# The heads' maxima with 128 columns and rows, zero beyond the 16 heads

## The chip, the cores and the metric

The kernel runs on one core of a Trainium2 chip. The metric is the device time of one execution in microseconds, of which less is better. The core has TensorE (matrix products, with a weight load ahead of each), VectorE, ScalarE, GpSimd and the queues that start transfers. In the rows they are PE and PEld, DVE, ACT, POOL and SP.

## The reference

Two sequences of 512 tokens with 128 features attend to 32 context tokens each, with 16 heads of 8 features; the result is added to the input, and a mixture of 32 experts (6 chosen by groups) with a shared expert follows. The part that the change touches is the softmax of the attention:

```python
q = (query @ Wq + bq).reshape(B, Sq, N_HEADS, HEAD).transpose(0, 2, 1, 3)
k = (key @ Wk + bk).reshape(B, Sk, N_HEADS, HEAD).transpose(0, 2, 1, 3)
scores = jnp.einsum('bhqd,bhkd->bhqk', q, k) / np.sqrt(HEAD).astype(np.float32)
attn = jax.nn.softmax(scores, axis=-1)
out = jnp.einsum('bhqk,bhkd->bhqd', attn, v)
```

## The kernel before

The work goes by batch (b = 0, 1) of 512 tokens, and a batch by four tiles t of 128 tokens or by four groups g of 4 heads with 32 keys (128 rows). Each engine runs its own list of instructions in the order in which it stands in the code, and semaphores tie the lists together.

The scores are made twice. First `scores(b, t)` (line 876) makes them roughly, with the tokens of one tile on the partitions and 16 heads x 32 keys on 512 columns. VectorE's `score_max` (line 636) takes the maximum over the keys of each head into `smax`, 16 numbers for each token. TensorE's `turn_max` (line 884) transposes these, four tiles of 128 x 16, into bank b, and ScalarE copies them (lines 509 and 519) to `smax_t`, 16 rows of 512 tokens. Then `shifted_scores(b, g)` makes the scores with high precision and the other way round, the keys of 4 heads on the partitions and 512 tokens on the columns: three products in `wide` (lines 846, 847 and 850, high and low parts of the operands), and a fourth (line 900), accumulated on top, that takes off the maxima. Its stationary operand is `neg_pick_r`, 16 x 128 for each group, -1 where the row is the head of the column and 0 elsewhere. ScalarE's `exps` (line 445) then makes the exponentials, `head_sums` (line 912) multiplies them with the values, VectorE's `attended` (lines 646 and 647) divides, and `turn_tiles` (line 857), `project` (line 921) and `residual` (line 655) follow.

The order on TensorE is written out by hand (lines 1013 to 1128). After `turn_max(0)` and the second batch's query comes a loop over g with `shifted_scores(0, g)` and `scores(1, g)` by turns; then `head_sums(0, ..)`, `turn_max(1)`, and the four `shifted_scores(1, g)` with transposes, the projection and `inject` of batch 0 among them.

On ScalarE the exponentials stand between copies of expert weights (`weights_high`, line 469). On VectorE the maxima and `attended` stand between subtractions that make the weights' low parts (`resident_low`, line 717). GpSimd (POOL) first sets constants, `neg_pick` last (lines 329 and 330); then it waits for the keys and masks them (`kblk_hi`, line 339); later it fills the table `pick` (lines 367 and 369) and makes low parts of weights too (`late_low`, line 400). Later still, VectorE's `scaled` (line 608) makes the normalised tokens `yn`, the router runs on VectorE, and the experts run on TensorE, with `spread` (line 973, 96 rows) and `turn_scores` (line 933, 32 rows) as the other products with fewer than 128 rows.

Of the kernel before, what the change touches and what calls it, by code (L numbers as in the profile page):

```python
# [23 lines left out]
F32R = mybir.dt.float32r  # L24
# [5 lines left out]
P = 128  # L30
B = 2
SEQ = 512
TPB = SEQ // P
T = B * SEQ
HEADS, HD, KEYS = 16, 8, 32
HPG = P // KEYS
HG = HEADS // HPG
# [40 lines left out]
def xattn_moe(nc, x_tok, small_in, weights_in, route_rows, out_t):  # L78
    ctx = ExitStack()
    with ctx:  # L80
        def sb(name, shape, dt=F32):
            return ctx.enter_context(nc.sbuf_tensor(name, shape, dt))

        def sem(name):
            return ctx.enter_context(nc.semaphore(name))
# [11 lines left out]
        def part(name):  # L97
            return small[:, SMALL_AT[name][0]:SMALL_AT[name][1]]
# [6 lines left out]
        ident = sb("ident", [P, P])  # L105
        ident_bf = sb("ident_bf", [P, P], BF16)
        head_of_row = sb("head_of_row", [P, HEADS])
        local_head = sb("local_head", [P, HPG, HD])
        neg_pick = sb("neg_pick", [HEADS, HG, P])
        neg_pick_r = sb("neg_pick_r", [HEADS, HG, P], F32R)  # L110
        pick = sb("pick", [PARTS * EXPERTS, PAIRS * P], BF16)


# [13 lines left out]
        xn_lo = sb("xn_lo", [P, T], F32R)  # L127
        q_hi = sb("q_hi", [P, T], F32R)
        q_lo = sb("q_lo", [P, T], F32R)
        smax = sb("smax", [P, B * TPB, HEADS])  # L130
        smax_t = sb("smax_t", [HEADS, T], F32R)
        rden = sb("rden", [P, B * TPB, HG, HPG])
        att_t = sb("att_t", [P, T])

# [40 lines left out]
        h = [sb(f"h{b}", [P, SEQ]) for b in range(B)]  # L175
# [4 lines left out]
        bank = [ctx.enter_context(nc.psum_tensor(f"bank{i}", [P, SEQ], F32)) for i in range(8)]  # L180
# [13 lines left out]
        ident_set = sem("ident_set")  # L194
        heads_set = sem("heads_set")
        neg_pick_set = sem("neg_pick_set")
        pads_set = sem("pads_set")
        pick_set = sem("pick_set")
        xb_ready = sem("xb_ready")
# [8 lines left out]
        smax_t_ready = sem("smax_t_ready")  # L208
# [38 lines left out]
        smax_t_done = sem("smax_t_done")  # L247
# [25 lines left out]
        def row(tensor, b):  # L273
            return tensor[:, b * SEQ:(b + 1) * SEQ]
# [29 lines left out]
        def _(pool):  # L304
            steps = [0]

            def step(ins):
# [23 lines left out]
                                    in_=neg_pick[:].rearrange("p g (h k) -> p g h k", h=HPG),  # L331
                                    compare_op=ALU.is_equal, fill=0.0, base=0,
                                    pattern=[[-HPG, HG], [-1, HPG], [0, KEYS]],
                                    channel_multiplier=1).then_inc(neg_pick_set, 1)

            pool.wait_ge(heads_set, 1)
            pool.wait_ge(k_hi_ready, 1)
# [86 lines left out]
        def _(act):  # L424
# [8 lines left out]
            def evacuate(dst, src, wait, n, ready):  # L433
                act.wait_ge(wait, n)
                nc.scalar.activation(dst, src, ACT.Copy).then_inc(ready, 1)

            def query(b):

                act.wait_ge(q_done, b + 1)
                nc.scalar.activation(row(q_hi, b), bank[2 + b][:], ACT.Identity,  # L440
                                     bias=part("bq")).then_inc(q_hi_ready, 1)
# [21 lines left out]
            def weights_high(*pairs):  # L463

                for pair in pairs:
                    if pair in W_CUTS:
                        act.wait_ge(w_in[W_CUTS.index(pair)], 16)
                    at = pair * W_PAIR
                    nc.scalar.activation(w_hi[pair][:], raw_w[:, at:at + split_width(pair)],  # L469
                                         ACT.Copy).then_inc(w_hi_ready, 1)  # L470
# [35 lines left out]
            load_table(ACT.Exp)  # L506
            evacuate(row(xn_hi, 1), bank[1][:], xn_t_done, 2, xn_hi_ready)
            weights_high(0)
            evacuate(row(smax_t, 0), bank[0][0:HEADS, :], smax_t_done, 1, smax_t_ready)
            query(1)  # L510
            exps(0, 0)
            weights_high(1)
# [3 lines left out]
            weights_high(3)  # L516
            exps(0, 3)
            weights_high(4, 5)
            evacuate(row(smax_t, 1), bank[1][0:HEADS, :], smax_t_done, 2, smax_t_ready)
            weights_high(6, 7)  # L520
            exps(1, 0)
            evacuate(row(att_t, 0), bank[2][:], att_t_done, 1, att_t_ready)
# [56 lines left out]
        def _(dve):  # L579
# [52 lines left out]

            def score_max(b, t):
                i = b * TPB + t
                dve.wait_ge(score_done, i + 1)
                nc.vector.tensor_reduce(out=smax[:, i], in_=bank[6 + t % 2][:].rearrange("p (h k) -> p h k", k=KEYS),
                                        op=ALU.max, axis=AXIS_X).then_inc(smax_ready, 1)

            def attended(b, half):
# [133 lines left out]
            for t in range(TPB):  # L773
                score_max(0, t)
# [3 lines left out]
                                    ALU.subtract).then_inc(small_hi_ready, 1)  # L778
            resident_low(0)
            score_max(1, 0)  # L780
            score_max(1, 1)
            query_low(1)
            score_max(1, 2)
# [38 lines left out]
            for n in range(AHEAD, AHEAD + 2 * B):  # L822
                b = n % B
# [10 lines left out]
            for n in range(AHEAD + 2 * B, UNITS):  # L834
                pair, b = n // B, n % B
# [6 lines left out]
        def _(pe):  # L842
# [36 lines left out]
            def turn_max(b):  # L879
                pe.wait_ge(xn_lo_ready, b + 1)  # L880
                for t in range(TPB):
                    i = b * TPB + t
                    pe.wait_ge(smax_ready, i + 1)
                    last = nc.tensor.transpose(bank[b][0:HEADS, t * P:(t + 1) * P], smax[:, i], ident[:])
                last.then_inc(smax_t_done, 1)

            def shifted_scores(b, g):
# [135 lines left out]
            for b in range(B):  # L1023
                last = nc.tensor.matmul(v_ps[:, b * P:(b + 1) * P], part("ctx4T")[:, b * P:(b + 1) * P],
                                        part("wv"), start=True, stop=True)
# [8 lines left out]
            scores(0, 3)  # L1034
            keep_warm(bank[4], 2)
            turn_max(0)
            query(1)
            pe.wait_ge(neg_pick_set, 1)
            for g in range(HG):
                shifted_scores(0, g)  # L1040
                scores(1, g)
            head_sums(0, (0, 1))
            turn_max(1)
            head_sums(0, (2, 3))
            shifted_scores(1, 0)
# [45 lines left out]
            for n in range(AHEAD, AHEAD + 2 * B):  # L1091
                pair, b = n // B, n % B
# [18 lines left out]
            for n in range(AHEAD + 2 * B, UNITS):  # L1111
                pair, b = n // B, n % B
# [57 lines left out]
```

## Time and profile before

| | |
|---|---|
| median of 2 runs | 140.49 us (140.21 to 140.77) |
| the profiled execution | 140.21 us |
| its span, first to last instruction | 138.5 us |
| busy in the span: TensorE products | 123.8 us (89%) |
| busy: weight loads, VectorE, ScalarE, GpSimd | 84.6, 90.9, 70.7, 83.0 us |
| mean granted TensorE clock | 0.975 of full speed |

An engine's busy time is a sum over stages with different limits; products on TensorE are pipelined, so that busy time there overlaps from one product to the next. The chain of waits tells which work set the end: it is followed back from the last instruction, at each step to what released it. "issue" is time in which an engine waited for nothing that the profile shows. Line numbers are those of the kernel before.

### The profile page before, as it was taken

The numbers are of one execution on the slowest core, as the hardware profiler recorded it, in microseconds if no ns is written. First come the engines' busy times: TensorE is split into PE (matmuls) and PEld (weight loads), VectorE is DVE, ScalarE is ACT, GpSimd is POOL, SyncE is SP. The second block draws the span as 40 slices with busy tenths as digits, with TensorE's granted clock in tenths as the row PEclk, the third lists the DMA queues.
The fourth block names the chain that finished last, engine by engine and source line by source line (L and its number), as shares of the span: only waits on it lengthen the run. The fifth ranks groups of instructions, "written<-read, shape, count | busy, mean of one in ns | idle before, by whom it ended". The sixth has DMA issues, their size and how long they took to land.

```text
span 138.5 us, 1754 instructions
## 1 busy us (share of the span) xinstructions
PE 123.8 (89%) x551; PEld 84.6 (61%) x551; DVE 90.9 (66%) x225; ACT 70.7 (51%) x127; POOL 83.0 (60%) x88
## 2 busy tenths in 40 slices
PE   5749899999999692899778999999999999999991
PEld 2234355966977571556446667677777777777760
DVE  0499965936599989348998466646565656565670
ACT  4105566657968631878333655554535454545511
POOL 6365999659696667327533588836565555555520
PEclk9986999999999999779999999999999999999999
DMA  4997000000000000000000000000000000000004
GB/s 117 395 428 338 0 0 0 5 2 0 0 0 0 2 2 0 5 0 0 0 0 0 2 0 0 5 0 0 0 0 0 0 5 0 0 0 0 2 0 151
DMA packets 1305, 5.06 MB, mean 37 GB/s; under 512 B 144, under 2 KB 144, under 8 KB 1168
## 3 DMA queue, kind: packets, MB, share of 16 engines
q1 hardware_dynamic: 1152, 4.39, 8.0%
q10 hardware_dynamic: 144, 0.56, 1.3%
q8 instruction: 4, 0.07, 0.2%
q14 instruction: 5, 0.04, 0.1%
HBM read 4.42 MB, written 0.52 MB: 36 GB/s over the span
## 4 chain that ended last, share of the span: by engine, by line
PE 59%; DVE 25%; ACT 6%; issue 4%; DMA 3%; POOL 1%; DVEq 0%; ACTq 0%; POOLq 0%
PE bank L846 15%; PE bank L850 15%; PE bank L847 14%; PE bank L973 5%; DVE routes L608 4%; DMA routes<-x_tok_dram 3%; DVE yn L608 3%; PE bank L912 2%; PE bank L900 2%; DVE h L746 2%; DVE stats L598 2%; DVE w_lo L717 2%; PE bank L876 2%; ACT L461 2%; DVE raw_w L731 1%
## 5 line engine op out<-in xcount | busy, mean ns | idle before, releaser
L377 POOL TENSOR_TENSOR q_lo<-h,q_hi 128x512 fp32r<-128x512 f32 x30 | 39.1, 1307 | 28.3 <-ACT q_hi L493 28.2
L476 ACT ACTIVATE act_g<-bank 128x512 f32<-128x512 f32 x34 | 20.1, 596 | 29.6 <-PE bank L850 28.7
L846 PE MATMUL bank<-yn_hi,w_hi 128*128 128x512 f32 x68 | 32.3, 475 | 1.8 <-DVE raw_w L731 1.8
L731 DVE TENSOR_TENSOR raw_w<-bank,act_g 128x512 f32<-128x512 f32 x28 | 19.3, 690 | 19.6 <-PE bank L850 19.2
L746 DVE TENSOR_TENSOR h<-bank,raw_w 128x512 f32<-128x512 f32 x32 | 22.1, 690 | 7.8 <-PE bank L973 5.8
L850 PE MATMUL bank<-yn_lo,w_hi 128*128 128x512 f32 x68 | 27.1, 399 | 0.0
L847 PE MATMUL bank<-yn_hi,w_lo 128*128 128x512 f32 x68 | 27.1, 398 | 0.0
L493 ACT ACTIVATE q_hi<-h 128x512 fp32r<-128x512 f32 x30 | 18.8, 627 | 7.9 <-DVE h L746 7.5
L846 PEld LDWEIGHTS bank<-yn_hi,w_hi 128*128 128x128 f32 x68 | 13.1, 193 | 4.9 <-DVE raw_w L731 2.9
L850 PEld LDWEIGHTS bank<-yn_lo,w_hi 128*128 128x128 f32 x68 | 12.9, 190 | 3.1
L846 PE MATMUL bank<-q_hi,w_hi 128*128 128x512 f32 x32 | 14.5, 453 | 0.0
L847 PEld LDWEIGHTS bank<-yn_hi,w_lo 128*128 128x128 f32 x68 | 13.0, 192 | 2.2
L400 POOL TENSOR_TENSOR w_lo<-raw_w,w_hi 128x384 fp32r<-128x384 f32 (+1 forms) x11 | 11.2, 1044 | 3.9 <-ACT w_hi L469 2.6
L973 PE MATMUL bank<-comb_t,pick 96*128 96x512 bf16 x32 | 12.8, 399 | 0.2
L850 PE MATMUL bank<-q_lo,w_hi 128*128 128x512 f32 x32 | 12.8, 400 | 0.0
L847 PE MATMUL bank<-q_hi,w_lo 128*128 128x512 f32 x32 | 12.5, 390 | 0.0
L385 POOL TENSOR_TENSOR raw_w<-raw_w,act_g 128x512 f32<-128x512 f32 x6 | 7.7, 1287 | 5.0 <-ACT raw_w L482 4.3
L973 PEld LDWEIGHTS bank<-comb_t,pick 96*128 96x128 bf16 x32 | 3.1, 98 | 9.5 <-issue 7.5
L461 ACT ACT_TABLE_LOAD x6 | 7.7, 1283 | 1.3 <-PEq L1162 1.2
L469 ACT ACTIVATE w_hi<-raw_w 128x384 fp32r<-128x384 f32 (+1 forms) x17 | 8.0, 506 | 0.0
L912 PEld LDWEIGHTS bank<-v_ext,routes 128*128 128x128 f32 x64 | 7.7, 192 | 0.1
L912 PE MATMUL bank<-v_ext,routes 128*128 128x36 f32 x64 | 7.6, 272 | 0.0
(133 smaller groups left out, 186.7 us busy)
## 6 DMA issues: line engine op xcount, KB each, us to landing
raw_w<-weights_dram SPq DMA_DIRECT2D x2, 576.0 KB, 6.2
raw_w<-weights_dram SPq DMA_DIRECT2D x1, 1152.0 KB, 10.6
raw_w<-weights_dram SPq DMA_DIRECT2D x1, 960.0 KB, 8.5
small<-small_dram ACTq DMA_DIRECT2D x1, 545.0 KB, 4.5
routes<-x_tok_dram SPq DMA_DIRECT2D x2, 256.0 KB, 4.5
out_t_dram<-att_t SPq DMA_DIRECT2D x2, 256.0 KB, 2.1
```

The lines of the kernel that those rows point to most:

```text
L377: nc.gpsimd.tensor_tensor(h_lo[j][:], (src or h[j])[:], h_hi[j][:].bitcast(F32), ALU.subtract).then_inc(h_lo_ready, 1)
L400: nc.gpsimd.tensor_tensor(w_lo[pair][:], raw_w[:, pair * W_PAIR:pair * W_PAIR + n], w_hi[pair][:].bitcast(F32), ALU.subtract).then_inc(lat ...
L461: nc.scalar.activation(act_scratch[:], eps_col[:], func).then_inc(table, 1)
L476: nc.scalar.activation(act_g[j][:], bank[2 + b][:], ACT.Silu).then_inc(silu_ready, 1)
L493: nc.scalar.activation(h_hi[j][:], src[:], ACT.Copy).then_inc(h_hi_ready, 1)
L731: nc.vector.tensor_tensor(gu[at][:], bank[4 + b][:], act_g[j][:], ALU.mult).then_inc(gu_ready, 1)
L746: nc.vector.tensor_tensor(h[j][:], route, gu[at][:], ALU.mult).then_inc(h_ready, 1)
L846: nc.tensor.matmul(out, lhs_t[0], rhs[0], start=start, stop=False)
L847: nc.tensor.matmul(out, lhs_t[1], rhs[0], start=False, stop=False)
L850: return nc.tensor.matmul(out, lhs_t[0], rhs[1], start=False, stop=stop)
L912: last = nc.tensor.matmul((bank[2 + b] if t < 2 else bank[b])[:, at:at + VE_W], probs[:, b, g, t * P:(t + 1) * P], v_ext[:, b, g], start=T ...
L973: nc.tensor.matmul(bank[6 + b][:], pick[:, bass.ds((pair - 1) * P, P)], row(comb_t, b), start=True, stop=True).then_inc(spread_done, 1)
```

## The change

The tensors of the maxima get 128 columns or rows in place of 16. `smax` holds 128 columns for each tile, zeroed once by a new memset on GpSimd behind `neg_pick` and ahead of the masking of the keys; VectorE writes the first 16 columns and waits once for the memset. The transposes have 128 stationary columns, ScalarE copies 128 rows, and line 900 multiplies 128 rows, of which 112 are zero in both operands.

```diff
-        neg_pick = sb("neg_pick", [HEADS, HG, P])
-        neg_pick_r = sb("neg_pick_r", [HEADS, HG, P], F32R)
+        neg_pick = sb("neg_pick", [P, HG, P])
+        neg_pick_r = sb("neg_pick_r", [P, HG, P], F32R)
-        smax = sb("smax", [P, B * TPB, HEADS])
-        smax_t = sb("smax_t", [HEADS, T], F32R)
+        smax = sb("smax", [P, B * TPB, P])
+        smax_t = sb("smax_t", [P, T], F32R)
+        smax_set = sem("smax_set")
                                     channel_multiplier=1).then_inc(neg_pick_set, 1)
+            nc.gpsimd.memset(smax[:], 0.0).then_inc(smax_set, 1)
-            evacuate(row(smax_t, 0), bank[0][0:HEADS, :], smax_t_done, 1, smax_t_ready)
+            evacuate(row(smax_t, 0), bank[0][:], smax_t_done, 1, smax_t_ready)
-            evacuate(row(smax_t, 1), bank[1][0:HEADS, :], smax_t_done, 2, smax_t_ready)
+            evacuate(row(smax_t, 1), bank[1][:], smax_t_done, 2, smax_t_ready)
             def score_max(b, t):
                 i = b * TPB + t
+                if i == 0:
+                    dve.wait_ge(smax_set, 1)
                 dve.wait_ge(score_done, i + 1)
-                nc.vector.tensor_reduce(out=smax[:, i], in_=bank[6 + t % 2][:].rearrange("p (h k) -> p h k", k=KEYS),
+                nc.vector.tensor_reduce(out=smax[:, i, 0:HEADS], in_=bank[6 + t % 2][:].rearrange("p (h k) -> p h k", k=KEYS),
-                    last = nc.tensor.transpose(bank[b][0:HEADS, t * P:(t + 1) * P], smax[:, i], ident[:])
+                    last = nc.tensor.transpose(bank[b][:, t * P:(t + 1) * P], smax[:, i], ident[:])
```

## Rows read from the trace of the kernel before

**Rows 1.** Chain of waits, 18 to 34 us: start us, us, what.
```profile
18.73 0.24 PE bank L850
18.96 0.42 PE bank L900
19.38 0.43 PE bank L876
19.81 0.23 PE bank L846
...
26.18 0.44 PE bank L884 x4
...
29.52 0.59 PE bank L857 x4
...
31.23 1.09 PE bank L921 x8
...
33.01 0.43 PE bank L900
...
33.47 0.60 ACT routes L445
```

**Rows 2.** Chain of waits, behind 34 us.
```profile
39.37 2.51 DVE w_lo L717 x2
...
50.83 4.01 DVE yn L608 x4
...
57.63 0.43 PE bank L847
...
79.27 0.25 PE bank L973
```

**Rows 3.** Timeline of weight loads: start us, us, engine line op out<-in [idle before <-releaser].
```profile
18.42 0.19 PEld L850 LDWEIGHTS bank<-q_lo,kblk_hi 128*128 128x128 f32 x1
18.89 0.18 PEld L900 LDWEIGHTS bank<-smax_t,neg_pick_r 16*128 16x128 f32 x1 [0.28 <-issue]
...
25.90 0.42 PEld L884 LDWEIGHTS bank<-ident,smax 128*16 128x16 f32 x4
...
29.45 0.42 PEld L857 LDWEIGHTS bank<-ident,routes 128*128 128x128 f32 x4 [0.24 <-DVE routes L647]
...
61.00 0.32 PEld L933 LDWEIGHTS bank<-ident,score_t 32*128 32x128 f32 x4 [0.37 <-issue]
```

**Rows 4.** Line 900: ns min/median/max; idle before it (us, times).
```profile
L900 PEld LDWEIGHTS bank<-smax_t,neg_pick_r x8: 181/181/182, 18.9 to 34.3; 16*128 16x128 f32 x8
...
  issue: 2.8, 8
```

**Rows 5.** Timeline of POOL, 7 to 27 us.
```profile
7.09 2.14 POOL L339 TENSOR_TENSOR kblk_hi<-k_hi,head_of_row 128x512 fp32r<-128x512 f32 x2 [2.44 <-ACT k_hi L502]
...
17.23 0.32 POOL L364 MEMSET masked<- 128x272 f32 x1
...
17.74 1.80 POOL L367 MEMSET pick<- 96x2048 bf16 x1
...
24.29 2.15 POOL L369 TENSOR_SCALAR_AFFINE_SELECT pick<-pick 96x2048 bf16<-96x2048 bf16 x1
```

**Rows 6.** Waits, 12 to 62 us: who for whom, us in total, times, longest.
```profile
ACT routes L445 <- PE bank L900: 4.3, 6, 1.5
...
DVE smax L636 <- PE bank L876: 2.8, 4, 0.9
```

**Rows 7.** Timeline of VectorE, 25 to 29 us.
```profile
25.12 1.73 DVE L717 TENSOR_TENSOR w_lo<-raw_w,w_hi 128x384 fp32r<-128x384 f32 x1
...
27.49 0.55 DVE L717 TENSOR_TENSOR w_lo<-raw_w,w_hi 128x384 fp32r<-128x384 f32 x1
28.36 0.36 DVE L646 RECIPROCAL rden<-bank 128x32 f32<-128x32 f32 x1 [0.32 <-PE bank L912]
```

**Rows 8.** Windows: us, PE PEld DVE ACT POOL busy, clock, DMA share, GB/s.
```profile
56.00:60.40 4.40, 4.36 (x15) 2.73 (x16) 0.84 (x2) 3.35 (x7) 1.27 (x1) 0.62 0.01 4
...
64.00:70.00 6.00, 5.04 (x20) 3.24 (x20) 5.54 (x23) 2.96 (x6) 3.69 (x4) 1.00 0.00 0
```

## Prediction

> **What bounds the kernel now.** I read the chain of waits first, in order of time. From 15.9 to 33.4 us it lies on TensorE almost without a break: this is the stretch in which the attention scores are made, shifted by their maxima and multiplied with the values, and it is the stretch that the change touches. At 33.47 ScalarE takes the chain over with an exponential [rows 1], keeps it up to 38.7, and VectorE holds it from there to 55.9; then TensorE again, with VectorE between, to the end [rows 2]. So a microsecond taken from TensorE before 33 us is on the path, and the question is how much of it arrives behind the two other engines.
>
> In the chain the reader is to compare neighbours. A product with 512 moving columns takes 0.23 or 0.24 us of it, whichever line it has. The product of line 900, which has 16 rows, takes 0.42, and the one right after it 0.43 (line 876 here), after which 0.23 returns [rows 1]. The moving operand has 512 columns in all of them, so the columns are not the reason. The weight loads say where the time goes: the load of line 850 starts without a gap behind the load before it, under a running product, while that of line 900 starts 0.28 us late with nothing to wait for ("issue") [rows 3]. Over the eight such loads this is 2.8 us [rows 4]. The same is seen at the only other narrow stationary operand, the one of 32 rows at 61.00, whose load starts 0.37 us late [rows 3]. The product of 96 rows in line 973 takes 0.25 in the chain, so it loses nothing [rows 2]. I read this as: going from many rows to 16 and back again empties the array each time, and neither load hides under the product before it.
>
> **The change part by part.** The stationary operand of line 900 becomes 128 x 128 and its moving operand 128 x 512, the shape of line 876 and lines 846 to 850. If the reading is right, L900 falls from 0.42 to 0.235 us and its follower from 0.43 to 0.235.
>
> - Batch 0: four L900, each followed by an L876: (0.42 - 0.235) + (0.43 - 0.235) = 0.38, four times, is 1.5 us.
> - Batch 1: three of its four L900 lie on the chain (the last is the one at 33.01; the fourth runs while ScalarE has the chain). Three times 0.19 is 0.57. The first is followed by four transposes, 0.59, where four transposes without such a switch in front take 0.44 [rows 1]: 0.15. The second is followed by the eight matmuls of the projection, 1.09; taking 0.12 off, as for the transposes and not quite as much, leaves 0.97. Together 0.84.
> - That is 1.5 + 0.84 = 2.3 us at 33.4.
>
> The other edits of TensorE: the eight transposes of the maxima get 128 stationary columns for 16. Four loads of 16 columns take 0.42, and four of 128 columns, in the transposes of the attention output, also 0.42 [rows 3], so I put them at nothing; the other bound is that each load of 128 columns costs its 0.19 of line 850 in full, eight times 0.085 more, 0.7 us. The Trainium skill (TensorE: Matmul & The Clock Gate, section LDWEIGHTS) speaks against the change here: a load takes its number of columns divided by 1.2 GHz, so 16 columns should take 13 ns and 128 some 107, and eight transposes would cost 0.75 us more, an estimate from that page, by which the time would be 139.0. The rows above do not bear it out, since both kinds follow each other at 0.105.
>
> POOL gets a memset of 128 x 1024 f32. None of that size is in the trace; 272 f32 columns take 0.32 us and 2048 bf16 columns, the same number of bytes, 1.80 [rows 5]. I take about 1.0, from the first, and keep 1.8 as the upper bound. It stands between lines 330 and 339, and in front of line 339 POOL sits idle for 2.44 us until 7.09 [rows 5]. That idle time hides it at either bound; without that cover 1.0 to 1.8 us would come onto the keys' path. The new wait of VectorE is in front of the first maximum, which needs scores made from the keys that line 339 masks, and POOL does the memset ahead of that line; so it is met before VectorE comes to it, and what is queued behind it on VectorE (query_low, resident_low, the later maxima) does not move. The memset and mask of the selector and the copies of the maxima by ScalarE keep their 512 columns and gain only partitions; as the columns set the time of such an operation, I put them at nothing. The output of VectorE's maxima has gaps between its 16-column pieces; the input of 512 columns is unchanged, so nothing again. No DMA changes.
>
> Will the other engines keep up in the faster stretch? A round of batch 0 shrinks from 1.54 to 1.17 us. ScalarE waits 4.3 us for TensorE before six exponentials and VectorE 2.8 us before four maxima [rows 6], about 0.7 each; the 0.38 fits in. Behind the stretch VectorE must have the first attention tiles ready for the transposes at 29.5. It has only a few tenths of slack there, so I take 0.1 off: 2.2. Behind 33.4 nothing depends on an absolute time (the last weights land long before), so ScalarE, VectorE and the rest shift together. One place gives something back: at 39.37 VectorE needs 2.51 us for two subtractions [rows 2] that take 0.55 alone [rows 7], since POOL runs a row of subtractions of about 1 us and VectorE gets in only between two of them. VectorE should arrive there a few tenths earlier against POOL's row than now; I put 0.1 for it, and leave a whole POOL step for the rivals. So the sum is 2.3 - 0.1 + 0.1 = 2.3 us.
>
> The profiled execution took 140.21 us, of which 138.5 are the span and 1.7 lie around it; it is the lower of two runs, 0.28 under their median. The span should become 136.2, that execution 137.9, and set against the median 140.49 the time is 138.2 us.
>
> **The rivals.**
>
> *VectorE behind POOL takes half back.* With 1.5 us gained VectorE reaches its subtraction of line 717, now at 25.12, at about 23.6. Today it takes 1.73 us there and ends at 26.85, 0.4 after POOL's last select on the pick table (24.29 to 26.44) [rows 5, 7], against 0.55 with POOL idle [rows 7]: it waits for POOL to finish. At 23.6 it would meet the select before that one. If it gets in between the two, it is done at 24.6, as in my sum; if it gets in only after the last, it ends at 26.85 as before. Behind it VectorE has two normalisations and one more subtraction to do before the attention tiles can be transposed, and the only idle time among them is 0.32 us before the second reciprocal [rows 7]. So at that point 0.3 us are left, plus the switches behind it (0.15, 0.19, 0.12 and 0.19 of the sum above): about 1.0 in all, 139.4 us with some 0.1 of a late start. The Trainium skill (SBUF — State Buffer, section SBUF: two separate sides) states such an exclusive lock of the port pair that the two engines share, held for the whole instruction; the trace agrees with 1.73 against 0.55, and no row here says who comes first between two selects. One POOL step lost at 39.37 gives the same size, 1.0 us. Against it: the two subtractions at 39.37 did get in one by one.
>
> *The same collision falls the other way.* If VectorE reaches the pair at 39.37 just ahead of the end of a POOL step, it saves one of about 1.0 us; or at 50.83, where four small products take 4.01 us [rows 2] because POOL runs three operations among them. Then the gain is 3.3 and the time 137.2.
>
> *The 16 rows are not the reason.* If the late load comes from the operand's writer or from the accumulation over two pairs of operands, nothing is gained: 140.5. For it: a load of 96 rows loses nothing, so row counts as such are not the rule. Against it: rows of 16 and 32 both show it, and nothing waits.
>
> *Slower by TensorE's clock.* In 56.0 to 60.4 the granted clock is 0.62 [rows 8], much of it at the lower of its two levels, 1.2 GHz, after TensorE had waited for VectorE's products at 50.83 to 54.8, and a product takes 0.43 in place of 0.235 [rows 2]. A faster TensorE waits more for VectorE. Where it is busy for 5.04 of 6 us, at 64 to 70, the clock is full [rows 8]. If that stretch and the next fell to the lower level as well, each as long as the one at 57, seven products each would lose 0.195: 2.7 us, and 140.9. It decides from 12 products at the lower level onward, which are 2.3 us. The rows show a fallen clock only behind the long wait, so this is unlikely.
>
> **How the numbers follow.** The forecast, 138.2 with its own range of 137.7 to 138.8, has a chance of 0.46. Half taken back (139.4): 0.19. One collision less (137.2): 0.20. No gain (140.5): 0.08. The clock (140.9): 0.04. Dearer transposes by 0.7 (138.9): 0.03, as both kinds of load run at one pace in the trace. The range of 137.0 to 139.8 leaves out no gain, the clock, and the lower tail of the better collisions, under 2 in 10. About 2% is what a measurement of this kernel tells from no change: under 137.7 is faster, over 143.3 slower. Faster takes the better collisions and a tail of the forecast: 0.26. Slower needs the clock case and more: 0.02. The rest, 0.72, is within 2%.
>
> **What would show it.** In the changed profile L900 should take 0.23 to 0.25 of the chain, its weight load start under the product before it, and the 2.8 us of issue be gone; the follower too. Rounds of batch 0 should be 1.17 us apart. The memset should end before 6.5 and line 339 still start at 7.09. The four loads of line 884 should follow each other at 0.105. The exponential now at 33.47 should start at about 31.2, and VectorE's four yn products, now at 50.83, at about 48.5. I am wrong if the load of L900 is still late, if the subtraction of line 717 ends at 26.85 again, or if a second stretch of low clock stands between 60 and 80 us.

## The result and the profile after

The changed kernel takes 136.33 us (median of 11 runs, 135.98 to 138.46) against 140.20 for the kernel before (10 runs beside it); the ratio is 0.9739, with an interval of 0.9706 to 0.9772. That is 3.9 us less, where 2.0 to 2.3 had been forecast, and below the range. Some executions of either kernel take some per cent longer at a lower clock; the ratios leave these out, a median given alone does not always.

The first profile of the changed kernel (138.46 us) has a stretch of lower clock between 36 and 43 us that most of its runs, to judge by their times, don't have, so the rows below come from a second profile of the same kernel (136.78 us, span 135.0). Lines 846, 847, 850, 876, 884, 900 and 921 of the kernel before are 850, 851, 854, 880, 888, 904 and 925 in it; 608, 665, 682, 687, 717, 857 and 940 are 610, 669, 686, 691, 721, 861 and 944. A kernel of the experiments with a line put in ahead counts one more.

The chain of waits of the changed kernel (start us, us, what):

```profile
17.73 0.23 PE bank L850
...
18.97 0.23 PE bank L854
19.20 0.23 PE bank L904
19.43 0.35 PE bank L880
19.78 0.23 PE bank L850
...
20.47 0.24 PE bank L904
20.71 0.23 PE bank L880
...
24.98 0.47 PE bank L888 x4
...
28.17 0.56 PE bank L861 x4
...
29.65 0.92 PE bank L925 x8
...
31.28 0.25 PE bank L904
...
31.55 0.60 ACT routes L447
...
37.42 1.91 DVE w_lo L721 x2
...
39.97 0.29 DVE sfc L669
...
42.06 0.30 DVE masked L686
...
42.39 0.48 DVE e_top L691 x4
...
47.18 4.02 DVE yn L610 x4
...
72.17 0.42 PE bank L944 x4
```

And lines of the same view of the kernel before that were not shown yet:

```profile
17.44 0.23 PE bank L846
...
42.52 0.29 DVE sfc L665
...
44.62 1.40 DVE masked L682
...
46.04 0.48 DVE e_top L687 x4
...
75.70 0.42 PE bank L940 x4
```

Three things are to be seen. First, line 904 takes 0.23 to 0.25 us where line 900 took 0.42, and the product behind it 0.23 where it took 0.43 [rows 1]; only the first L880 still takes 0.35, as it waits for the second batch's query. The loads follow without a gap (the timeline of weight loads):

```profile
20.08 0.19 PEld L904 LDWEIGHTS bank<-smax_t,neg_pick_r 128*128 128x128 f32 x1
20.31 0.19 PEld L880 LDWEIGHTS bank<-kblk_hi,q_hi 128*128 128x128 f32 x1
...
24.70 0.50 PEld L888 LDWEIGHTS bank<-ident,smax 128*128 128x128 f32 x4
```

Second, one can lay the marks of the two chains (their start times) side by side. The query's product starts 0.29 us later in this execution (17.44 to 17.73). The first exponential of the chain starts at 31.55 for 33.47, 1.92 earlier, which is 2.2 us gained in the stretch. At sfc (a sum of the router) the lead is 42.52 - 39.97 = 2.55; at e_top, behind masked, 46.04 - 42.39 = 3.65; at yn 50.83 - 47.18 = 3.65; at the transposes of the second batch's weights 75.70 - 72.17 = 3.53; at the end of the span 3.5. So 2.2 us come from the stretch that the change touches, 0.6 more between 31.5 and 40, and 1.1 at one operation of VectorE, masked, which takes 0.30 for 1.40.

Third, behind 47 us nothing more is gained or lost. The four yn products still take 4.0 us [rows 2].

### The profile page after: what moved, and what is told of

Its sections match the earlier page's. It is cut to its first block, busy times and chain, and to the rows that moved or that the text cites. A ratio compares the mean times of both kernels' runs of the same rounds, so it can differ in the third digit from the quotient of the medians.

```text
span 136.7 us, 1756 instructions
## 1 busy us (share of the span) xinstructions
PE 123.9 (91%) x551; PEld 88.2 (64%) x551; DVE 89.5 (65%) x225; ACT 70.7 (52%) x127; POOL 84.0 (61%) x89
## 4 chain that ended last, share of the span: by engine, by line
PE 69%; DVE 19%; issue 4%; DMA 3%; ACT 2%; POOL 1%; DVEq 0%; POOLq 0%
PE bank L850 17%; PE bank L854 16%; PE bank L851 16%; PE bank L916 5%; PE bank L977 5%; DVE routes L610 4%; DMA routes<-x_tok_dram 3%; DVE yn L610 3%; PE bank L861 2%; DVE stats L600 2%; DVE raw_w L735 2%; DVE h L750 1%; PE bank L904 1%; PE bank L925 1%; PE bank L1131 1%
## 5 line engine op out<-in xcount | busy, mean ns | idle before, releaser
L850 PE MATMUL bank<-yn_hi,w_hi 128*128 128x512 f32 x68 | 33.1, 487 | 1.8 <-DVE raw_w L735 1.8
L854 PE MATMUL bank<-yn_lo,w_hi 128*128 128x512 f32 x68 | 27.6, 406 | 0.0
L851 PE MATMUL bank<-yn_hi,w_lo 128*128 128x512 f32 x68 | 27.6, 406 | 0.0
L850 PEld LDWEIGHTS bank<-yn_hi,w_hi 128*128 128x128 f32 x68 | 13.6, 200 | 5.2 <-DVE raw_w L735 2.9
L851 PEld LDWEIGHTS bank<-yn_hi,w_lo 128*128 128x128 f32 x68 | 13.5, 198 | 2.3
L916 PEld LDWEIGHTS bank<-v_ext,routes 128*128 128x128 f32 x64 | 8.6, 210 | 0.3
L916 PE MATMUL bank<-v_ext,routes 128*128 128x36 f32 x64 | 8.4, 288 | 0.0
```

The costliest lines, as they stand in the source:

```text
L850: nc.tensor.matmul(out, lhs_t[0], rhs[0], start=start, stop=False)
L851: nc.tensor.matmul(out, lhs_t[1], rhs[0], start=False, stop=False)
L854: return nc.tensor.matmul(out, lhs_t[0], rhs[1], start=False, stop=stop)
L916: last = nc.tensor.matmul((bank[2 + b] if t < 2 else bank[b])[:, at:at + VE_W], probs[:, b, g, t * P:(t + 1) * P], v_ext[:, b, g], start=T ...
```

## The experiments

After the first reading there were two questions: is it the rows of line 900 alone, and where do the 1.7 us beyond the stretch come from? Theory A: VectorE and POOL hold each other up behind 33 us, and the shift changed which of them comes first. Theory B: TensorE's clock, which fell at 57 us in the kernel before [rows 8], falls elsewhere.

**The changed kernel once more.**

> The changed kernel once more, for a profile without the second stretch of low clock that its first profile shows at 35 to 43 us. Theory A (the gain beyond the 2.3 us of the attention stretch comes from VectorE meeting fewer of POOL's instructions between 33 and 56 us): the exponential of the second batch's third group starts at 31.2 us as before, and VectorE reaches the four yn products of the second batch about 3.7 us earlier than the kernel before (50.83), at some 47.1; masked (1.39 us there) takes 0.3. Rival B (it comes from TensorE's clock at 56 to 60 us): yn of the second batch starts at 48.5, and the products right behind it take 0.235 instead of 0.43.

One run took 139.0 us; this profile has a lower clock too, at 27 to 30 and 40 to 44 us, and neither mark was hit: yn starts at 49.79, with TensorE on the chain up to 46 us. Only the durations are of use: the pair of subtractions takes 1.99 and masked 0.29, as theory A wants.

**Rows without columns, columns without rows, and other row counts.** The first gives line 900 its 128 rows and keeps the transposes at 16 columns (cut, "..." marks lines left out; ScalarE also waits for the memset):

```diff
-        neg_pick_r = sb("neg_pick_r", [HEADS, HG, P], F32R)
+        neg_pick_r = sb("neg_pick_r", [P, HG, P], F32R)
...
-        smax_t = sb("smax_t", [HEADS, T], F32R)
+        smax_t = sb("smax_t", [P, T], F32R)
...
+            nc.gpsimd.memset(smax_t[:].bitcast(F32), 0.0).then_inc(smax_set, 1)
...
-            evacuate(row(smax_t, 1), bank[1][0:HEADS, :], smax_t_done, 2, smax_t_ready)
+            evacuate(row(smax_t, 1)[0:HEADS], bank[1][0:HEADS, :], smax_t_done, 2, smax_t_ready)
```

> Line 900 alone gets 128 rows: neg_pick and smax_t have 128 rows, the rows beyond 16 of smax_t are zeroed once by POOL; the transposes of the maxima and their copies stay 16 wide. If the switch of rows is the whole cause: 136.3 us, as the full change. If the transposes' 16 columns cost something as well: above it, by up to 0.7 us.

136.96 us as median of four runs (136.21 to 138.21), ratio 0.9744 (0.9668 to 0.9821): by the ratio the whole gain. Two of the four runs took 137.55 and 138.21; the profile of the first has the low clock at 39 to 43 us. The others are the changed kernel in which line 904 reads fewer rows (16, 64, 96):

```diff
-                nc.tensor.matmul(bank[4 + g % 2][:], neg_pick_r[:, g], row(smax_t, b),
+                nc.tensor.matmul(bank[4 + g % 2][:], neg_pick_r[0:64, g], row(smax_t, b)[0:64],
```

> All of the change but line 900 keeps 16 rows: it reads the first 16 of the 128 rows. If the switch of rows is the whole cause: 140.2 us as before, or up to 0.2 above for the 128-column transposes. If the transposes' columns matter by themselves: below 139.5.

140.73 us, ratio 1.0002 (0.9965 to 1.0038): the 128 columns by themselves neither give nor cost.

> The change with line 900 reading 64 of the 128 rows. If any row count under 128 costs the switch: 140.2. If only up to 32 rows do (96 in line 973 loses nothing): 136.3. In between if a switch to 64 rows is cheaper. The load before line 900 late by 0.3 us with issue in front, or not, tells which.

140.47 us, ratio 1.0007 (0.9955 to 1.0059): 64 rows cost what 16 do. The trace of line 904 with 64 rows:

```profile
L904 PEld LDWEIGHTS bank<-smax_t,neg_pick_r x8: 182/183/183, 18.9 to 34.3; 64*128 64x128 f32 x8
L904 PE MATMUL bank<-smax_t,neg_pick_r x8: 491/492/498, 18.9 to 34.3; 64*128 64x512 f32 x8
...
  issue: 2.8, 8
```

> The change with line 900 reading 96 of 128 rows. As line 973 with 96 rows loses nothing: no issue in front of the load of line 900, 0.235 of the chain for each, and the exponential of the second batch's group 2 at 31.2 us. If any count under 128 costs the switch: 0.42 each, the exponential at 33.5.

136.21 us in a single run. In its trace line 904 has no idle time in front of it, and its products take 0.40 us for the 0.49 of 64 rows:

```profile
L904 PE MATMUL bank<-smax_t,neg_pick_r x8: 394/399/401, 18.9 to 32.0; 96*128 96x512 f32 x8
```

So the cause of the stretch's gain is settled: it is the row count of line 900, with the border somewhere between 64 and 96 rows, and the other edits are neutral. That the array is emptied at the switch is the reading of the late loads. The Trainium skill (TensorEngine Tiling (Array Packing), section Key Properties) says that changing the tiling mode drains the TensorE. Its section Available Configurations lists modes of 32, 64 and 128 rows; the runs agree for rows, if 96 rows run in the mode of 128. That section has modes of 32 and 64 columns too; the transposes of 16 columns stood without a gap between products of 128 [rows 3], and 128 columns alone gave nothing, so they paid no such drain, but whether they ran in one of those modes no run shows.

**The clock.** Ten products of zeros in front of the second batch's yn transposes, where TensorE waited, in the kernel before and in the changed one ("filled" below):

```diff
+            keep_warm(bank[7], 10)
             turn_tiles(bank[3], yn, 1, yn_ready, 2 * TPB, yn_t_done)
```

> The kernel before with ten products of zeros (128 x 512, about 2.35 us) put in front of the second batch's yn transposes, where TensorE has nothing to do from 52.4 to 54.9 us. If the low clock at 57 to 60.4 follows from that idle time: it is gone, and the time is 139.1 us, the 1.4 us of seven products at 0.43 instead of 0.235 less. If the clock falls there for another reason: 140.5.

139.28 us, ratio 0.9936 (0.9907 to 0.9964). In its profile the clock is full from 13 to 75 us: the low clock at 57 followed from the wait. It cost 1.1 us from one profiled span to the other (138.5 and 137.4) and 0.9 by the ratio.

> The changed kernel with the same ten products. Theory A (the gain beyond 2.3 us is VectorE meeting POOL less, whatever the clock does): 3.7 us under the kernel before with the same filling, 135.4 us when that stands at 139.1. Theory B (the gain beyond 2.3 is mostly that the low clock at 57 us no longer falls into the work): 136.2 as the changed kernel, 2.3 to 3.0 under the filled kernel before.

135.35 us, ratio 0.9664 (0.9592 to 0.9736). The filled kernels stand 3.9 us apart, as the unfilled do. So theory B falls: the clock takes about 1 us from both, and the difference isn't its work. The filled changed kernel lies under both: four of its five runs took 135.2 to 135.4, the profiled one 136.78, with a low clock at 26 to 30 us.

**The time given back in front.** One product of zeros behind each of the eight shifted scores:

```diff
                 shifted_scores(0, g)
+                keep_warm(bank[0], 1)
```

> The changed kernel with one product of zeros (128 x 512, 0.235 us) behind each of the eight shifted scores, 1.9 us in all, seven of them on the chain. If the gain is nothing but TensorE's time in front of 33 us and what follows from it: the exponential of group 2 of the second batch starts at about 32.9 us and the time is 138 to 139. If half or more of the gain has another source: under 137.5.

137.95 us, ratio 0.984 (0.9773 to 0.9908), at the edge of the first expectation, and the chain shows why:

```profile
33.05 0.60 ACT routes L447
...
38.92 1.75 DVE w_lo L721 x2
...
43.41 0.30 DVE masked L686
```

The stretch is only 0.4 us faster than before, and yet the pair of subtractions and masked keep what they gained. So these 1.7 us are not in proportion to the lead: a small lead is enough for them. What masked hangs on stands in the timelines of POOL and of VectorE in the kernel before:

```profile
44.58 1.27 POOL L385 TENSOR_TENSOR raw_w<-raw_w,act_g 128x512 f32<-128x512 f32 x1 [1.14 <-ACT raw_w L482]
```

```profile
44.62 1.39 DVE L682 TENSOR_TENSOR masked<-sfc,g_sel 128x128 f32<-128x128 f32 x1
```

POOL's product came 0.04 us ahead of masked, and masked ended only behind it. In the changed kernel masked starts at 42.06, and POOL's product at 42.36:

```profile
42.36 2.54 POOL L387 TENSOR_TENSOR raw_w<-raw_w,act_g 128x512 f32<-128x512 f32 x2 [0.51 <-ACT raw_w L484]
```

**The meeting itself.** In the kernel before, POOL holds its product until masked is done:

```diff
+            pool.wait_ge(vec_step, 33)
             gated(0)
```

> The kernel before with one wait more: POOL begins gated(0) only when VectorE's masked step of the first batch is done, so that the two can't meet. In the kernel before POOL's instruction starts at 44.58 and masked at 44.62 takes 1.39 us. If the meeting costs what it seems to: masked takes 0.3, and the time falls by 1.1 us, to 139.3 (139.2 to 139.5). If VectorE only loses it again further on, or the wait of POOL costs as much: 140.2 to 140.5.

139.07 us, ratio 0.9919 (0.9871 to 0.9966): 1.1 by the ratio. Its runs fall in two groups, 137.95 to 138.07 and 138.89 to 139.43, as those of the kernel before beside it do (139.20 to 139.34 and 140.30 to 140.70); from group to group it is 1.2 to 1.4, but a median depends on how many runs fell in which. The profile is of an execution of 150.4 us; masked takes 0.29 in it. So it was repeated with the filling:

> The kernel before with the ten products of zeros and with POOL's gated(0) held until masked is done. Theory: 1.1 us under the filled kernel before (139.28), 138.2, whatever the clock. Rival (the meeting costs little, and the 139.07 of the kernel with the wait alone came from the clock): 139.0 to 139.3.

138.33 us, ratio 0.9849 (0.9772 to 0.9926), about 1.0 under the filled kernel before. The wait alone, in the old kernel, gives about what masked gave in the changed one.

The other way round, the changed kernel with VectorE made late by n extra bn_stats ahead of the router:

```diff
+            for t in range(3):
+                nc.vector.bn_stats(spare[:, t], tile_of(x, 0, t))
             route_groups(0)
```

> The changed kernel with one extra bn_stats (0.22 us) on VectorE ahead of the first batch's router. In the profile with 96 rows masked starts 0.31 us ahead of POOL's gated(0). By the theory of the meeting masked still comes first and takes 0.3: 136.5, 0.2 above the changed kernel.

136.82 us as median of four (136.03 to 138.81), ratio 0.9757 (0.967 to 0.9845); masked takes 0.29. In that profile a low clock at 39 to 43 us makes POOL's product late (43.44, masked at 41.91), so how near the two came otherwise it doesn't show.

> The same with three extra bn_stats (0.65 us). By the theory of the meeting masked now starts behind POOL's gated(0) and is held until that ends: 1.4 to 1.6 us above the changed kernel, 137.7 to 137.9. If the gain is not tied to that meeting: 0.65 above, 136.9.

138.00 us, ratio 0.9856 (0.9787 to 0.9925): 1.7 above the changed kernel for a delay of 0.65. VectorE meets POOL again, at two operations in its profile (of an execution of 140.83 us), behind POOL's product at 43.77:

```profile
43.83 1.25 DVE L686 TENSOR_SCALAR g_sel<-g_mark 128x32 f32<-128x32 f32 x1
45.12 1.32 DVE L687 TENSOR_TENSOR masked<-sfc,g_sel 128x128 f32<-128x128 f32 x1
```

Two such meetings would cost 2.1 and the runs show 1.0 beside the delay, so in the other runs it may have been one. For masked theory A stands: taken away in the old kernel the meeting gives 1.0 to 1.1, and brought back in the changed one it costs about as much beside the delay. The 0.6 us at the pair of subtractions was not tried by itself.

**Further along the same line.** If POOL holds up VectorE at yn too, POOL can wait there. First until the four yn products are done (with the filling):

```diff
             deviation(1)
+            pool.wait_ge(yn_ready, 2 * TPB)
             gated(2)
```

> The changed kernel with the ten products of zeros ahead of the second batch's yn transposes, and POOL holding gated(2) until VectorE's four yn products of that batch are done. They take 4.0 us there now because POOL runs three instructions among them, and 1.1 for the first batch. If POOL's instructions can wait without anyone waiting for them: yn takes 1.1, and the time falls by up to 2.9 from 135.4, to 132.5 to 133.5. If POOL's late work then delays the experts as much: 135 to 135.5.

135.71 us, ratio 0.9693 (0.9625 to 0.976): nothing gained over the filled changed kernel (135.35). The timeline of VectorE shows that the meeting moved on:

```profile
47.23 1.11 DVE L611 TENSOR_SCALAR yn<-routes,mv,rstd 128x128 f32<-128x128 f32 x4 [0.24 <-POOL rstd L394]
48.27 0.22 DVE L713 CAST comb<-comb 128x128 bf16<-128x128 f32 x1
48.52 1.33 DVE L714 TENSOR_TENSOR comb_r<-comb 128x128 f32<-128x128 f32 x1
49.89 1.18 DVE L715 CAST comb<-comb_r 128x128 bf16<-128x128 f32 x1
51.10 1.26 DVE L716 TENSOR_TENSOR comb<-comb_r,comb 128x128 bf16<-128x128 f32 x1
```

Then until these are done as well (`comb3_ready`), with the filling and without:

> The changed kernel with the ten products of zeros and POOL's gated(2) held until VectorE's comb parts of the first batch are done as well, since with the wait for yn alone the meeting moved on to them (1.33, 1.18 and 1.26 us for three operations of 0.3). If these meetings are on the path and POOL's instructions are not: yn 1.1 and the parts 0.3 each, 2.5 to 3.0 us under 135.4, so 132.5 to 133.0. If POOL's late instructions become the bound: 134.5 to 135.5.

135.19 us (two runs at 134.5, two at 135.8 and 136.1), ratio 0.9651 (0.9556 to 0.9747). Here the ten products themselves stood on the chain, up to 50.8 us.

> The changed kernel with POOL's gated(2) held until VectorE's comb parts of the first batch are done, without the products of zeros: in the run with both, the ten products ran until 50.8 us, behind VectorE's yn at about 48, so they hid what the wait of POOL gave. If VectorE's meetings with POOL are on the path behind masked too: yn 1.1 us for 4.0, and 2.5 to 3.0 us under the changed kernel (136.3), 133.3 to 133.8. If something else sets that stretch: 135 to 136.3.

135.51 us as median of four (134.10, 134.28, 136.74 and 136.77), without an interval. In the profiled execution (134.28) yn takes 1.12 and the parts 0.29 at most, and POOL takes over the chain:

```profile
45.90 1.03 POOL rstd L394
...
49.21 1.27 POOL raw_w L387
...
51.06 0.59 ACT yn_hi L438
```

ScalarE's silu now waits for POOL's late product, so the two best runs lie 2.1 us under the changed kernel and not 2.9. Nor are all of the 2.1 the meetings': TensorE's clock at 53 to 57 us is 0.57 in the profile of the changed kernel and full in this one (one window of each, the changed kernel first):

```profile
54.00:55.00 1.00, 1.00 (x4) 0.57 (x3) 0.00 (x0) 1.00 (x1) 0.96 (x1) 0.50 0.00 0
```

```profile
54.00:55.00 1.00, 0.90 (x7) 0.45 (x5) 0.61 (x1) 1.00 (x4) 0.20 (x1) 1.00 0.00 0
```

The filling, which removed that low clock alone, gave 1.0; against the filled changed kernel (135.35) 1.1 are left. The other two runs lie above the median of the changed kernel (136.33). So the meetings do bound that stretch in part; that this version is better is not shown.

**The changed kernel, undisturbed.**

> The changed kernel itself, for a profile in which TensorE's clock is full from 13 to 50 us. Theory (the gain is 2.2 us in front of 33 us, 0.6 us at the pair of subtractions behind yn_lo, 1.1 us at masked): the exponential at 31.2 to 31.5, the pair 1.9 to 2.0 us for 2.51, masked 0.3 for 1.39, yn of the second batch at about 47.0 for 50.83. Rival (the rows of the 96-row kernel are not those of the changed one): one of these is off by more than 0.4.

136.66 us; its profile is the one shown in the section on the result: 31.55, 1.91, 0.30 and 47.18 with a start 0.29 later. The split is that which the theory named.

## Why the prediction was wrong, point by point

- *The switch of rows.* Right. L900 went from 0.42 to 0.23 to 0.25, the follower to 0.23, the 2.8 us of issue are gone, rounds are 1.17 us apart once the query is there. The transposes behind take 0.56 for 0.59 (0.44 forecast; the first waits for VectorE's tiles, 0.34 us), the projection 0.92 for 1.09 (0.97 forecast). The sum of 2.3 us at 33.4 measured 2.2. One of the readings behind it holds only in part: the 32 rows at 61.00 have a late load, but the same line at 40.59, behind products of 36 columns, has no gap listed.
- *The transposes.* Right at nothing: four take 0.47 of the chain for 0.44. The 0.75 us for eight that the prediction estimated from the Trainium skill (TensorE: Matmul & The Clock Gate, section LDWEIGHTS) would be 0.38 for four; 0.03 was measured.
- *The memset.* It takes 0.95 us, hidden, and POOL still sits idle 1.6 us behind it:

```profile
4.64 0.95 POOL L336 MEMSET smax<- 128x1024 f32 x1
7.21 2.15 POOL L341 TENSOR_TENSOR kblk_hi<-k_hi,head_of_row 128x512 fp32r<-128x512 f32 x2 [1.61 <-ACT k_hi L504]
```

- *VectorE behind POOL takes half back.* This rival fell. The subtraction that took 1.73 us [rows 7] met the second select and got in behind it, done at 24.67 for the 24.6 of the sum; the next one then met the third and took 1.34, and the chain lost no more than the tenth for which the transposes waited:

```profile
23.92 0.75 DVE L721 TENSOR_TENSOR w_lo<-raw_w,w_hi 128x384 fp32r<-128x384 f32 x1
...
25.75 1.34 DVE L721 TENSOR_TENSOR w_lo<-raw_w,w_hi 128x384 fp32r<-128x384 f32 x1
```

- *"One place gives something back ... I put 0.1 for it, and leave a whole POOL step for the rivals."* This is the step that failed. The term measured 1.7 in place of 0.1: 0.6 at the pair of subtractions that I had named, and 1.1 at masked, which I had not. The row was there to see in the chain of before: 1.40 us for an operation on 128 x 128 elements, where sfc, of the same size, takes 0.29. I asked which stalls the shift might bring and took up two places, not every one on the chain where VectorE is many times longer than an operation of its kind needs. "ScalarE, VectorE and the rest shift together" was the premise, and it didn't hold: the pair came 1.95 us earlier (39.37 to 37.42), POOL's row of subtractions only 1.59:

```profile
37.26 6.18 POOL L400 TENSOR_TENSOR w_lo<-raw_w,w_hi 128x384 fp32r<-128x384 f32 x6 [1.23 <-DVE yn L608]
```

```profile
35.67 6.19 POOL L402 TENSOR_TENSOR w_lo<-raw_w,w_hi 128x384 fp32r<-128x384 f32 x6 [1.23 <-DVE yn L610]
```

A stall that was lost by 0.04 us is a coin that any shift throws again; that both fell for the change is luck, not its merit.

- *The rival "the same collision falls the other way"* had the mechanism and the sign, with one step of 1.0 us and 137.2. Two places fell the same way together, 136.3, and the first may have made the second: without the 0.6 at the pair masked would start at 42.7, behind POOL's product at 42.36, where a delay of 0.65 did bring the meeting back. The range ended at 137.0 as if only one could.
- *The 16 rows are not the reason.* Fell. Its argument, that 96 rows lose nothing, was right in fact: the border lies between 64 and 96.
- *Slower by TensorE's clock.* Fell as the reason of a loss: the low stretch behind yn came again at 53 to 57 us and cost 1.0, as in the kernel before (0.9 to 1.1), so it cancels out.

## What to carry to other kernels

A narrow product (16 or 64 rows here) between full ones was paid for twice, before it and behind it, 0.38 us in all; look for weight loads that start late for "issue", and pad the operand with zeros if the rows are free. When a stage in front becomes faster, list all places behind it where an operation takes several times as long as its like, and see which engine it waited for and by how little it lost: each of them is settled anew, they hang together, and the range has to hold several of them at once.

## What the runs showed of the hardware that I had not expected

The border of the row switch: 64 rows have the same 2.8 us of late loads over eight as 16 do, 96 have none.

The clock can fall while TensorE is recorded as busy. In the first profile of the changed kernel the windows are (us, then busy time of PE, PEld, DVE, ACT, POOL, then the clock):

```profile
30.00:36.30 6.30, 6.30 (x46) 5.57 (x44) 4.33 (x16) 5.86 (x12) 4.99 (x7) 1.00 0.00 0
36.30:43.10 6.80, 6.75 (x25) 5.21 (x25) 5.89 (x26) 2.98 (x5) 5.12 (x5) 0.50 0.00 0
```

TensorE shows no idle time in the 6.3 us before 36.3, but behind 32 us it did short work, transposes and products of 36 columns (head_sums); then it ran at 1.2 GHz for 6.8 us, and that execution took 138.46 us. The profile of the kernel before did not show it in that place. It was no single case: five more profiles of kernels without the late loads have such a stretch at clock 0.50 before 45 us (at 27 to 30 and 40 to 44 in the one of 139.0 us, at 39 to 43 with the 128 rows alone and with one extra bn_stats, at 26 to 30 with three of them and in the filled changed kernel), while the one of the changed kernel shown above and the one with 96 rows have none. What decides it was not tried.
